# Mixture-of-experts kernel: hi and lo weight halves in separate regions, four weight loads gathered at one tile, later conversions one tile on

### Which function is being tuned?

```python
probs = jax.nn.softmax(jnp.einsum('bsh,he->bse', x, Wr), axis=-1)   # x: (8, 512, 256), E = 9
topk_w, topk_idx = jax.lax.top_k(probs, 2)
topk_w = topk_w / jnp.sum(topk_w, axis=-1, keepdims=True)
cw = jnp.zeros((T, E)).at[jnp.arange(T)[:, None], idxf].add(wf)
gate = jax.nn.silu(jnp.einsum('th,ehi->tei', xf, Wg))               # Wg, Wu: (9, 256, 704)
hidden = gate * jnp.einsum('th,ehi->tei', xf, Wu)
out = jnp.einsum('tei,eih,te->th', hidden, Wd, cw)                  # Wd: (9, 704, 256)
```

### Which lines change?

It lays the hi halves of an expert's three pieces side by side in the first half of the expert's region, and the lo halves in the second; the matmuls read them there. Pieces 5 to 8 are all loaded in iteration 1, ahead of the transpose of iteration 2. Pieces 18 and later are converted one tile later. The scale sum of pieces 24 to 26 no longer waits for its own predecessor's lo half.

```diff
-        begin.update({n: 2 * n - 9 for n in range(12, 18)})
-        begin.update({n: 2 * n - 10 for n in range(18, 3 * E - 3)})
-        begin.update({3 * E - 3: 37, 3 * E - 2: 40, 3 * E - 1: 43})
+        begin.update({n: 2 * n - 9 for n in range(12, 3 * E - 3)})
+        begin.update({3 * E - 3: 38, 3 * E - 2: 41, 3 * E - 1: 44})
...
-            o = k * EW + 2 * j * I
-            hi, lo = bigf[:, o:o + w], bigf[:, o + w:o + 2 * w]
+            o = k * EW + j * I
+            hi, lo = bigf[:, o:o + w], bigf[:, o + EW // 2:o + EW // 2 + w]
...
-                if 2 <= t <= SOLO:
-                    load_piece(t + 3)
+                if t == 1:
+                    load_piece(5)
+                    for n in range(AHEAD, AHEAD + 3):
+                        load_piece(n)
                 if t == SOLO:
                     load_piece(3 * E - 3)
...
-                                     bigh[:, bass.ds(o + (4 * j + 2 * wp + k) * I + 352 * h, 352)], start=(n == 0), stop=(n == 5))
+                                     bigh[:, bass.ds(o + wp * EW + (2 * j + k) * I + 352 * h, 352)], start=(n == 0), stop=(n == 5))
...
-                m = e.matmul(ps[:, 7, 0:H], hTE_(t)[:, hc_, :], bigh[:, bass.ds(o + 8 * I + (6 * wp + c) * H, H)],
+                m = e.matmul(ps[:, 7, 0:H], hTE_(t)[:, hc_, :], bigh[:, bass.ds(o + wp * EW + 4 * I + H * c, H)],
...
-                    w.wait_ge("lo", n - 2 if n >= 3 * E - 3 else AHEAD)
+                    w.wait_ge("lo", AHEAD)
```

### What does the profiler show before the change?

How to read it: one execution, slowest core, us unless ns; L and a number is a source line. 1 busy time by engine, 2 the same in 40 slices (tenths; PEclk the granted TensorE clock), 3 DMA queues, 4 the chain that set the end, 5 groups by cost and what they waited for, 6 DMA issues and landing times.

```text
span 677.1 us, 15648 instructions
## 1 busy us (share of the span) xinstructions
PE 589.3 (87%) x4161; PEld 406.1 (60%) x4165; DVE 509.2 (75%) x1364; ACT 440.6 (65%) x739; POOL 372.4 (55%) x586
## 2 busy tenths in 40 slices
PE   4977885877886367999999999999999999999983
PEld 1233333765765145767777777776777777777752
DVE  4656997478889879888888888888776666666650
ACT  1566995698794656878877787776664444444430
POOL 2022662018787884666666665666666555555542
PEclk9887997889898579999999999999999999999995
DMA  7614000236665766998898989786767675555553
GB/s 220 190 37 98 1 0 1 87 105 197 185 222 177 259 209 172 215 187 192 192 194 164 189 167 200 179 135 135 147 125 117 112 112 112 112 112 113 96 90 43
DMA packets 160436, 94.80 MB, mean 140 GB/s; under 512 B 112980, under 2 KB 153572, under 8 KB 160356
## 3 DMA queue, kind: packets, MB, share of 16 engines
q1 hardware_dynamic: 146660, 75.28, 46.8%
q0 software_dynamic: 13696, 18.51, 15.5%
HBM read 44.20 MB, written 23.61 MB: 100 GB/s over the span
## 4 chain that ended last, share of the span: by engine, by line
PE 55%; DVE 16%; issue 7%; DMA 7%; POOL 6%; ACT 5%; SPq 2%; POOLq 1%; DVEq 0%; ACTq 0%
PE ps L676 28%; PE ps L687 15%; POOL rows L1497 4%; DMA out<-small 4%; DMA small<-small 2%; PE ps L570 2%; DVE big L1378 2%; PE ps L655 2%; DVE small L1018 1%; PE ps L728 1%; PE ps L600 1%; DVE big L1192 1%; PE ps L552 1%; PE ps L622 1%; PE ps L611 1%
## 5 line engine op out<-in xcount | busy, mean ns | idle before, releaser
L676 PE MATMUL ps<-big,small 128*128 x1608 | 252.0, 313 | 2.6 <-ACT big L877 1.4
L676 PEld LDWEIGHTS ps<-big,small 128*128 128x128 f16 x1608 | 156.7, 98 | 81.5 <-issue 5.1
L1535 POOL DMA_INDIRECT out<-small x67 | 110.3, 1647 | 145.8 <-DVE small L1315 136.5
L687 PE MATMUL ps<-big,small 128*128 x1139 | 137.9, 276 | 5.6 <-DVE small L1315 4.3
L687 PEld LDWEIGHTS ps<-big,small 128*128 128x128 f16 x1139 | 109.3, 98 | 19.7 <-issue 6.9
L883 ACT ACTIVATE small<-small 128x704 f16<-128x704 f32 x67 | 52.6, 785 | 80.3 <-DVE small L1290 79.8
L1306 DVE SCALAR_TENSOR_TENSOR small<-small 128x64 f16<-128x64 f32 (+1 forms) x134 | 72.4, 581 | 20.6 <-ACT small L887 20.6
L1290 DVE SCALAR_TENSOR_TENSOR small<-ps,small 128x704 f32<-128x704 f32 x67 | 63.5, 948 | 24.1 <-PE ps L676 23.4
L887 ACT ACTIVATE small<-small 128x704 f16<-128x704 f32 x67 | 59.1, 882 | 28.2 <-DVE small L1300 28.2
L1497 POOL DMA_INDIRECT rows<-small x64 | 65.9, 1029 | 18.0 <-issue 16.7
L1508 POOL TENSOR_SCALAR small<-small 128x1 f32<-128x1 f32 x67 | 72.9, 1089 | 0.0
(11 more groups left out here) (242 smaller groups left out, 1021.3 us busy)
## 6 DMA issues: line engine op xcount, KB each, us to landing
small<-rows SPq DMA_DIRECT2D x67, 130.0 KB, 2.7
big<-in_Wg SPq DMA_DIRECT2D x8, 704.0 KB, 5.1
big<-in_Wu SPq DMA_DIRECT2D x8, 704.0 KB, 5.2
big<-in_Wd SPq DMA_DIRECT2D x8, 640.0 KB, 5.0
big<-in_xT SPq DMA_DIRECT2D x8, 512.0 KB, 3.8
small<-in_xT SPq DMA_DIRECT2D x16, 256.0 KB, 4.0
out<-big SPq DMA_DIRECT2D x16, 256.0 KB, 3.1
rows<-small SPq DMA_DIRECT2D x10, 130.0 KB, 2.2
```

The source lines that it names most:

```text
L676: m = e.matmul(ps[:, 2 * j + h, 0:352], xsT_(t)[:, 2 * xp + k, :], bigh[:, bass.ds(o + (4 * j + 2 * wp + k) * I + 352 * h, 352)], start=(n ...
L687: m = e.matmul(ps[:, 7, 0:H], hTE_(t)[:, hc_, :], bigh[:, bass.ds(o + 8 * I + (6 * wp + c) * H, H)], start=(n == 0), stop=(n == len(terms) ...
L1535: e.indirect_dma_start(out=out[:, :], out_offset=bass.IndirectOffsetOnAxis(ap=tok_(t), axis=0), in_=yw_(t), in_offset=None, compute_op=ALU ...
```

### How long did it take before?

| | |
|---|---|
| time, median of 3 runs | 680.16 us (678.74 to 680.28) |
| the profiled execution | 678.74 us, span 677.1 us |
| TensorE busy | 589.3 us, 87% of the span |
| VectorE, ScalarE, GpSimd busy | 75%, 65%, 55% of the span |
| mean granted TensorE clock | 0.937 |
| gate and up projections (line 676), down (line 687), of tiles 5 to 71 | 252.0 us, 137.9 us |
| DMA | 94.80 MB, mean 140 GB/s |

### What was expected?

The prediction took TensorE as the bound from 300 us on. It summed 680.2 + 6.5 (transpose wait) - 2.5 (idle time) - 1 (later transposes) + 0.8 (last lo half) to about 684 us, 8 in 10 between 678.5 and 690.

### Faster or slower?

Slower: a run takes 0.92% more time than it did.

| | before | after |
|---|---|---|
| time, median of 7 runs | 680.28 us (676.90 to 682.43) | 689.41 us (684.01 to 691.50) |
| ratio to before | | 1.0092, 95% interval 1.0064 to 1.0120 |
| the profiled execution, span | 677.1 us | 684.6 us |
| TensorE busy | 589.3 us | 591.1 us |

Some executions of the kernel after ran longer than its others, at a lower granted clock, and they stand in the median but not in the ratio, so the ratio is the measure. 0.0092 x 680.28 is 6.3 us slower; the two spans differ by 7.5 us. TensorE did the same work (4161 matmul records in both) and was busy 1.8 us longer, so most of the loss is idle time of TensorE.

What follows compares the result with a forecast made beforehand.

Steps and rivals of the forecast that it cites:

- TensorE is the bound later on: From 300 us on TensorE is busy 20.00 of 20 us, so waits in the first tiles reach the end, less idle time.
- The transpose lands at 269 to 272 us and TensorE stands 5 to 8 us: Second transpose, behind about 3.0 MB of gathered loads: issued some 5 us later, holding its down projection; 6.5 us in the sum.
- 2 to 3 us fall into idle time, and about 1 us comes back later: Idle time at 260 to 300 us absorbs part (2.5 us in the sum); later transposes without loads beside them return 1 us.
- The later conversions cost up to 1 us: Pieces 18 to 26, one tile later: only the last lo half meets tile 43's down projection late; 0.8 us in the sum.
- The layout and the dropped wait cost nothing: Moved halves leave every matmul, conversion and byte unchanged; dropped scale-sum waits guard work long done: nothing for either.
- The way to the other side: Queues interleave loads and second transpose; freed DMA time removes the 8.46 us wait: about 678 us; faster by over 0.3%: 0.17.

### Why was the prediction right, and where its terms were off?

The main cause was named and holds: the transpose that brings the second tile's hidden values to TensorE stands behind four weight loads of about 3.0 MB in the same queue. In the trace of the kernel before it was issued at 256.25 us and its down projection started at 264.32 us with no wait for it; after, it was issued at 260.99 us, landed 9.67 us later, and TensorE waited 6.26 us. With the loads put back the kernel was level with before (ratio 1.0000, 0.9950 to 1.0050), against 1.0092 (1.0064 to 1.0120) with them. With the same four loads issued right behind the transpose the wait was gone (1.0015, 0.9969 to 1.0062). With as many transfers ahead but an eighth of their bytes it was gone too; with half the loads ahead it was 0.55 us. So it is bytes issued ahead of it, not a burst near by, and not the time to issue them. The packets agree: before, the transpose's data moved from 257.4 us, 1.2 us after its issue; after, it began to move at 265.4 us, 4.4 us after its issue, when the loads had nearly drained. No run issued the loads or the transpose from another queue, so what that would do stays untested.

Point by point:

- TensorE is the bound later on, so a wait of the first tiles reaches the end. Right, with what idle time absorbs: the second down projection was 6.4 us late, the last but one 7.0 us.
- The transpose lands at 269 to 272 us and TensorE stands 5 to 8 us. Right: about 270.7 us and 6.26 us, but the size is in part luck. The forecast was the bytes of the loads at 223 GB/s, 13.5 us, and nothing for the transpose's own data. The trace shows the loads draining in 10.0 us, at 302 GB/s, and the transpose then taking 5.3 us from its first packets to its landing, where it had taken 2.7 us before; the two misses partly cancel. The Trainium skill, page "DMA: Bandwidth & Descriptors", section "Queues, rings and completion order", says that each DMA engine consumes the descriptors of SyncE's queue in ring order, and takes turns, packet by packet, only between queues. By it each engine starts a transpose's data behind the loads issued ahead of it on the same queue; the transpose's packets that began at 265.4 us, behind the loads, and the on-time transpose when the loads stood behind it, agree.
- 2 to 3 us fall into idle time, and about 1 us comes back later. Right in kind and nearly in size: 2.4 us by the third down projection, and 1.5 us more by the sixth, where a 1.11 us wait of before is gone.
- Left out: what the hole does to TensorE's clock. The granted clock fell from 1.00 (2.4 GHz) to 0.50 (1.2 GHz) after TensorE had stood still from 264.4 us on, and the next 17 and 12 matmuls took 3.81 and 2.18 us where they had taken 2.02 and 1.97: 2.0 us. The Trainium skill, page "TensorE: Matmul & The Clock Gate", section "What's actually happening", has half rate as the default that activity lifts, and idleness bringing it back; the 0.50 of 268 to 270 us agrees.
- The later conversions cost up to 1 us, at the down projection of tile 43. Right place, too small: 1.5 us. The forecast took the last lo half as converted at once behind the product of the hidden values on VectorE; in the trace VectorE first waited 0.39 us for ScalarE's hi half, which had itself waited 1.32 us for the scale. All five kernels run with the later conversions have this wait, and none of the three that convert as before.
- The layout and the dropped wait cost nothing. Right: alone they gave 1.0004 (0.9956 to 1.0051).
- The way to the other side was that the queue would let the transpose pass the loads, and the kernel take about 678 us. It did not happen: the transpose waited.

The forecast was 3.8 us more than before, 684 us, with a range of 678.5 to 690. Measured by the traces: the late start 6.4, the half clock 2.0, absorbed 2.4, given back 1.5, the lo half 1.5, more waits for later transposes 0.6: 6.4 + 2.0 - 2.4 - 1.5 + 1.5 + 0.6 is 6.6 us, and 0.4 us that the profile puts down to nothing makes the 7.0 us at the last but one down projection. The two terms that were off most are the clock, 2.0 us that the forecast left out, and the lo half, 1.5 us for 0.8. The time came out near the top of the range: 689.41 us by the median, and 6.3 us more than before by the ratio (1.0092).

What stays open: gathering the loads in the kernel before, with nothing else changed, gave 1.0056 (1.0005 to 1.0108) and a wait of 3.5 us, not 6.3. It shows the same wait in the same place, but a smaller one. There the transpose landed in 7.5 us, in the full change in 9.7 us. The loads drained alike (297 and 302 GB/s); from its first packets to its landing the transpose took 2.8 us there and 5.3 us in the full change, by one trace of each. Why is open.

### What carries over to other kernels?

A prefetch isn't free just because the DMA engines have time to spare: ask what is issued behind it on the same queue, when that is wanted, and how many bytes stand ahead of it over the DMA rate of that window. Here one place in the queue decided: four loads ahead of a transpose that had been issued 8 us before its use (and landed in 3.9 us) cost some 6 us in the changed kernel and some 4 us in the kernel before (ratio 1.0056), and right behind the transpose nothing that could be measured. And price a hole in TensorE's work with what its clock loses behind it, read from matmul durations behind other holes of the same trace.

### What did the runs show of the hardware that had not been expected?

- Issuing the second transpose took SyncE's queue 1.40 us with the queue clear, 1.89 us behind 1.5 MB, and behind 3.0 MB 5.01 us in the changed kernel and 4.40 us in the kernel before with the loads gathered; behind eight small transfers (0.38 MB) it was 1.40 us again. So the backlog reaches back into the issue: behind 3.0 MB the row load that follows started at 266.79 us, 5.8 us after the transpose began, against 2.9 us before.
- A hole of 6.3 us in TensorE's work (264.4 to 270.7 us) cost 2.0 us more behind it, at the half clock; the clock was back at 1.00 in the window of 276 to 278 us.
- From its first packets to its landing the second transpose took 2.7 us before, 2.8 us right behind 3.0 MB of loads in the kernel before, and 5.3 us right behind them in the changed kernel, where the DMA engines moved 96 GB/s at a share of 1.11 between 266 and 268 us. Why is open.
- The stages ahead of the tile loop, whose code is the same, differ from execution to execution: the first transpose was issued between 247.56 and 255.27 us. In the two executions where it was issued last, the granted clock of the first 60 us was 0.78 and 0.82, against 0.84 to 0.86 in the others. The difference is as large as the effect studied, so traces have to be compared from an event near the change on.
